# Gate and up projections by one level of Strassen's algorithm, with a ring of four weight slots

## What was changed

For each quarter and sequence, the 512 x 512 x 512 products of gate and of up are cut into 2 x 2 blocks of 256, and seven block products are made from sums of blocks in place of eight (the Winograd form). A block product is 12 multiplies of 256 columns. The four sums of weight blocks and the four of rows are made in float32 by GpSimd before the split into high and low parts, so seven parts are split where there were four. The results are put together from PSUM: ScalarE copies two of them aside, VectorE and GpSimd add. Weights come in chunks of 512 KB, in a ring of four slots of 14 x 256 columns (gate, up, down, gate ...). TensorE's order is now up of step i, gate of step i+1, down of step i, with two sets of four PSUM banks in turn. In place of the gate after the last step, the key and the first two query projections of the attention run. The rows of a sequence for the FFN are normed and mixed one HGRN step later than before, those of the last sequence in the first two FFN steps. The down projection is as before.

Sizes, and which block of weights and rows and which bank each product takes:

```diff
+CH_BIG, CH_FFN, CH_ATT = 3 * D, 2 * D, U_ATT // 4
 HGRN_CHUNKS = -(-U_HGRN // CH_BIG)
+HALF, QUARTER = L // 2, L
+U_PART = 7 * HALF
+RING = 2 * U_PART
 SLOT1 = U_HGRN
...
+W_COLS = 4 * RING
+W_HGRN = W_COLS - U_HGRN
+FIRST_FFN = HGRN_CHUNKS
+FIRST_ATT_CHUNK = FIRST_FFN + 6 * NQ
+N_CHUNKS = FIRST_ATT_CHUNK + 4 * (NKV + 1)
+PRODUCTS = ((0, 1, 0), (3, 5, 1), (4, 4, 2), (5, 3, 3), (1, 2, 0), (6, 0, 1), (2, 6, 3))
...
+        HGRN_BANKS, ATT_BANKS, MIX_BANKS = (0, 1, 2, 3), (6, 7, 6, 7), (0, 1, 5, 3)
+        FFN_BANKS = ((4, 5, 6, 7), (0, 1, 2, 3))
```

The queue of transfers:

```diff
+            def early_chunk(k):
+                eng.wait_ge(w_lo, k - 1)
+                eng.dma_start(cols(stage, (k % 2) * CH_BIG, CH_FFN), w_in[k, :, 0:CH_FFN]).then_inc(w_half[k % 2], 16)
+            def flip_fy(b):
+                for p in range(2):
...
+                early_chunk(FIRST_FFN + b)
                 if b < B - 1:
...
+                    flip_y(b + 1, b + 1)
+                if b:
+                    flip_fy(b - 1)
+            for k in range(FIRST_FFN + B, FIRST_FFN + B + 3):
+                early_chunk(k)
+            flip_fy(B - 1)
+            for k in range(FIRST_FFN + B + 3, FIRST_ATT_CHUNK):
+                early_chunk(k)
```

TensorE:

```diff
+            def strassen(i, z, b, w_slot, banks_free, kept_sem, sum_sem, w_reads, ready):
+                free = dict(zip(range(4), banks_free))
+                for j, jy, k in PRODUCTS:
+                    first = k in free
+                    if first:
+                        for sem_, count in free.pop(k):
+                            pe.wait_ge(sem_, count)
+                    elif k < 2:
+                        pe.wait_ge(kept_sem, 2 * i + k + 1)
                     else:
...
+                        pe.wait_ge(sum_sem, w_reads)
+                    y_hi, y_lo, yo = (yT_h, yT_l, b * NC * L + jy * QUARTER) if jy < 4 else (yx_h, yx_l, b * 3 * QUARTER + (jy - 4) * QUARTER)
+                    for m in range(2):
+                        for c in range(2):
+                            wo, yc = w_slot + c * U_PART + j * HALF + m * P, slice(yo + c * HALF, yo + (c + 1) * HALF)
+                            last = mm3(bank[FFN_BANKS[z][k]][:, m * HALF:(m + 1) * HALF], cols(w_h, wo, P), cols(w_l, wo, P),
+                                       y_hi[:, yc], y_lo[:, yc], first and m == 0 and c == 0, m == 1 and c == 1 and (not first or k == 2), True)
+                    last.then_inc(ready, 1)
+            def gate(q, r):
+                i = 4 * q + r
+                if isinstance(i, int) and i == 0:
+                    free = (((u_done, NC * B), (ms_out, B)),) + ((),) * 3
+                else:
+                    free = tuple(((x_new, X_FFN + NT * (i - 2) + k + 1),) for k in range(4))
+                if isinstance(q, int) and q == 0:
+                    pe.wait_ge(fy_flipped, 128 * (r + 1))
+                pe.wait_ge(w_lo, FIRST_FFN + 6 * q + 2)
+                strassen(i, r % 2, r, ring(3 * q), free, gate_kept, gate_sum, 4 * i + 2, gate_ready)
+            def up(q, r):
+                i = 4 * q + r
+                pe.wait_ge(w_lo, FIRST_FFN + 6 * q + 4)
+                strassen(i, r % 2, r, ring(3 * q + 1), (((silu_done, 4 * i + 1),), ((gate_sum, 4 * i + 3),), (), ((gate_sum, 4 * i + 4),)),
+                         up_kept, up_sum, 5 * i + 2, up_ready)
+            def down(q, r):
+                i = 4 * q + r
+                pe.wait_ge(w_lo, FIRST_FFN + 6 * q + 6)
+                pe.wait_ge(gated_lo, 4 * i + 4)
                 for t in range(NT):
...
+                    pe.wait_ge(up_sum, 5 * i + (3, 4, 4, 5)[t])
+                    back(FFN_BANKS[r % 2][t], t, gated_h, gated_l, ring(3 * q + 2), (0, 1, 2, 3), True, True,
+                         lambda c: (c // 2 * 2 + t // 2) * QUARTER + c % 2 * HALF - t // 2 * HALF).then_inc(out_ready, 1)
+            def ffn_quarter(q):
+                for r in range(B):
+                    up(q, r)
+                    if r < B - 1:
+                        gate(q, r + 1)
+                    elif not (isinstance(q, int) and q == NQ - 1):
+                        gate(q + 1, 0)
+                    else:
+                        att_begin()
+                    down(q, r)
...
+                if isinstance(it, int) and it == 0:
+                    pe.wait_ge(x_new, X_ATT)
...
+                pe.wait_ge(w_lo, FIRST_ATT_CHUNK + 3)
+                pe.wait_ge(x_new, X_ATT - NT)
+                key(0, 5)
+                query(0, 0, 6)
+                query(0, 1, 7)
```

ScalarE (`mixed_hi` in the HGRN steps and, with `weights`, in the FFN):

```diff
+            def mixed_hi(k, dst):
+                ffn_chunk_there(act, k)
+                buf = k % 2
+                nc.scalar.activation(cols(w_h, dst, 3 * HALF), cols(stage, buf * CH_BIG + HALF, 3 * HALF), ACT.Copy, scale=S_W)
+                act.wait_ge(w_mix, 4 * mixed_before(k) + 4)
+                nc.scalar.activation(pairs(cols(w_h, dst + 3 * HALF, 4 * HALF)), mixed4, ACT.Copy, scale=S_W).then_inc(w_hi, 1)
...
+                    if c == 3 and not first:
+                        fy_hi_rows(b - 1, 0)
...
+                if not first:
+                    fy_hi_mixed(b - 1, 0)
+                    fy_hi_rows(b - 1, 1)
+                mixed_hi(b + FIRST_FFN, b * U_PART)
+                if not first:
+                    fy_hi_mixed(b - 1, 1)
...
+            def ffn_quarter(q):
+                final = isinstance(q, int) and q == NQ - 1
+                for r in range(B):
+                    nq, nr = (q, r + 1) if r < B - 1 else (q + 1, 0)
+                    more = not (final and r == B - 1)
+                    weights_early(q, r)
+                    keep_up(q, r, 0)
+                    keep_up(q, r, 1)
+                    hi(q, r, 0)
+                    hi(q, r, 3)
+                    if q_is(q, 0) and r < 2:
+                        if r == 0:
+                            fy_hi_rows(B - 1, 0)
+                    hi(q, r, 1)
+                    if more:
+                        keep_gate(nq, nr, 0)
+                    hi(q, r, 2)
+                    if more:
+                        keep_gate(nq, nr, 1)
+                        silu(nq, nr)
+                    else:
+                        rope_hi(0, 0, k_h[:, 0:L])
+                        rope_hi(1, 1, q_h[:, 0:L])
+                    if q_is(q, 0) and r == 0:
+                        fy_hi_mixed(B - 1, 0)
+                        fy_hi_rows(B - 1, 1)
+                    if q_is(q, 0) and r == 1:
+                        fy_hi_mixed(B - 1, 1)
+                    if r:
+                        weights(q, (0, 0, 1, 3)[r])
+                    if final and r:
+                        ln_hi_part(N_ATT + r - 1, r - 1)
+                    if not more:
+                        rope_hi(2, 0, q_h[:, L:2 * L])
```

VectorE (its `mixed_lo` subtracts as `mixed_hi` copies; `fy_rows` norms two row blocks, `fy_lo_rows` and `fy_lo_mixed` write the low parts of the plain and the mixed rows):

```diff
+                    if c == 3 and not first:
+                        fy_lo_rows(b - 1, 0)
...
+                    if c == 2 and not first:
+                        fy_rows(b - 1, 0)
                 make_u(3)
                 lo_u(3)
+                if not first:
+                    fy_lo_mixed(b - 1, 0)
+                    fy_rows(b - 1, 1)
                 dve.wait_ge(ms_ready, b + 1)
 
                 back_scale = (S_U * S_W) ** 2
                 nc.vector.tensor_scalar(ms[:, :], bank[4][:, 0:NT], back_scale / D, EPS * back_scale, ALU.mult, ALU.add).then_inc(ms_out, 1)
+                mixed_lo(b + FIRST_FFN, b * U_PART)
+                if not first:
+                    fy_lo_rows(b - 1, 1)
                 dve.wait_ge(rms_done, b + 1)
...
+            def gate_sums(q, r, parts):
+                i, z = 4 * q + r, FFN_BANKS[r % 2]
+                t1 = kept[:, kept_at(r, 0)]
+                if 0 in parts:
+                    dve.wait_ge(gate_ready, 7 * i + 3)
+                    dve.wait_ge(gate_kept, 2 * i + 1)
+                    nc.vector.tensor_tensor(t1, bank[z[2]][:, :], t1, ALU.add).then_inc(gate_sum, 1)
+                for part, n, k, count in ((1, 3, 3, 4), (2, 1, 1, 6), (3, 2, 3, 7)):
+                    if part in parts:
+                        dve.wait_ge(gate_sum, 4 * i + 1)
+                        dve.wait_ge(gate_ready, 7 * i + count)
+                        nc.vector.tensor_tensor(gated[:, tile(r, n)], bank[z[k]][:, :], t1, ALU.add).then_inc(gate_sum, 1)
+            def up_sums(q, r):
+                i, z = 4 * q + r, FFN_BANKS[r % 2]
+                t1, first = kept[:, kept_at(r, 0)], summed[:, 0:QUARTER]
+                s_up = PROJ * S_G
+                dve.wait_ge(up_ready, 7 * i + 3)
+                dve.wait_ge(up_kept, 2 * i + 1)
+                nc.vector.scalar_tensor_tensor(out=t1, in0=bank[z[2]][:, :], scalar=s_up, in1=t1, op0=ALU.mult, op1=ALU.add).then_inc(up_sum, 1)
+                dve.wait_ge(up_sum, 5 * i + 1)
+                dve.wait_ge(up_ready, 7 * i + 4)
+                if not (isinstance(i, int) and i == 0):
+                    dve.wait_ge(up_fix, 4 * (i - 1) + 4)
```

(159 more changed lines are left out.)

270 lines of the change are left out of this document (175 added, 95 removed).

## What the kernel has to compute

```python
def _L0_ffn_ref(x, w_gate, w_up, w_down):        # DIM_HIDDEN = 2048
    gate = jnp.einsum('bsd,hd->bsh', x, w_gate)
    up = jnp.einsum('bsd,hd->bsh', x, w_up)
    gated = jax.nn.silu(gate) * up
    return jnp.einsum('bsh,dh->bsd', gated, w_down)
...
x = x + _L0_attn_ref(_layernorm(x), Wi, Wf, Wg, g_norm_weight, Wo)
x = x + _L0_ffn_ref(_layernorm(x), w_gate, w_up, w_down)
x = x + _L1_attn_ref(_layernorm(x), Wqkv, Wo)
x = x + _L1_ffn_ref(_layernorm(x), W, b, lora_A, lora_B, gate_w, gate_b)
```

## Baseline

| | |
|---|---|
| time, median of three | 1505.23 us (1504.34 to 1508.77) |
| profiled execution: time, span, mean granted TensorE clock | 1506.65 us, 1504.8 us, 0.981 |
| TensorE busy, weight loads busy | 1422.8 us (95%), 752.7 us (50%) |
| VectorE, ScalarE, GpSimd busy | 846.3 us (56%), 562.9 us (37%), 523.1 us (35%) |
| chain that ended last, by engine | TensorE 74%, issue 10%, GpSimd 7%, VectorE 4%, ScalarE 3% |
| a VectorE product or update of 128 x 512 (L1009, L931) | 0.69 us |
| a ScalarE copy of 128 x 512 to float16 (L727), a Silu (L723) | 0.62 us, 0.60 us |
| a GpSimd add of 128 x 512 (L1265) | 1.29 us |
| a weight load (LDWEIGHTS) | 98 ns |
| split of one weight chunk in the FFN: ScalarE (L656), VectorE (L868) | 1.44 us, 1.70 us |

### Profiler output for the unedited kernel

How to read it: one execution, slowest core, us unless ns; L and a number is a source line. 1 busy time by engine, 2 the same in 40 slices (tenths; PEclk the granted TensorE clock), 3 DMA queues, 4 the chain that set the end, 5 groups by cost and what they waited for, 6 DMA issues and landing times.

```text
span 1504.8 us, 27923 instructions
## 1 busy us (share of the span) xinstructions
PE 1422.8 (95%) x9088; PEld 752.7 (50%) x9088; DVE 846.3 (56%) x1501; ACT 562.9 (37%) x1159; POOL 523.1 (35%) x422
## 2 busy tenths in 40 slices
PE   5898988999999999999989999999999999998878
PEld 3343433444444444444455565666666656655434
DVE  6778763233323333454767566666666666787663
ACT  4354322221222222222445454454454454444200
POOL 1232310000000000000566666666666666655250
PEclk9999998999999999999999999999999999999989
DMA  6233211000010000121266445545545545455422
GB/s 240 49 77 73 53 29 64 21 21 21 21 42 21 21 21 25 34 66 46 53 120 116 93 97 114 108 98 115 108 98 115 106 100 110 85 119 110 80 61 84
DMA packets 312313, 114.17 MB, mean 76 GB/s; under 512 B 302416, under 2 KB 302416, under 8 KB 312272
## 3 DMA queue, kind: packets, MB, share of 16 engines
q1 hardware_dynamic: 312272, 113.66, 34.1%
HBM read 34.97 MB, written 4.19 MB: 26 GB/s over the span
## 4 chain that ended last, share of the span: by engine, by line
PE 74%; issue 10%; POOL 7%; DVE 4%; ACT 3%; DMA 1%; SPq 1%; POOLq 0%; ACTq 0%; DVEq 0%
PE bank L347 25%; PE bank L349 24%; PE bank L348 24%; POOL p_hl L1285 2%; POOL r_cos L1265 2%; SPq L294 1%; ACT y_h L665 1%; POOL ao_hl L1291 1%; POOL w_l L1271 1%; DMA stage<-w_in 1%; PE bank L472 1%; ACT p_e L752 1%; POOL sig_i L1245 1%; ACT w_h L741 1%; DVE stats L877 0%
## 5 line engine op out<-in xcount | busy, mean ns | idle before, releaser
L347 PE MATMUL bank<-yT_h,w_h 128*128 (+1 forms) x1040 | 397.9, 383 | 25.9 <-DVE u L968 11.5
L348 PE MATMUL bank<-yT_l,w_h 128*128 (+1 forms) x1040 | 397.8, 382 | 0.0
L349 PE MATMUL bank<-yT_h,w_l 128*128 (+1 forms) x1040 | 397.2, 382 | 0.0
L1285 POOL TENSOR_TENSOR p_hl<-p_e,p_hl 128x512 f16<-128x512 f32 (+1 forms) x128 | 177.0, 1404 | 180.0 <-ACT p_hl L761 179.9
L1237 POOL TENSOR_TENSOR rstd<-var,minus_half 128x4 f32<-128x4 f32 x16 | 18.1, 1129 | 534.9 <-DVE var L885 534.7
L347 PEld LDWEIGHTS bank<-yT_h,w_h 128*128 (+1 forms) x1040 | 102.3, 98 | 148.9 <-DVE u L968 13.5
L931 DVE SCALAR_TENSOR_TENSOR x<-bank,x 128x512 f32 (+1 forms) x128 | 88.3, 690 | 142.0 <-PE bank L349 141.8
L349 PEld LDWEIGHTS bank<-yT_h,w_l 128*128 (+1 forms) x1040 | 102.5, 99 | 123.5 <-issue 3.9
L752 ACT ACTIVATE p_e<-bank,sneg 128x512 f32<-128x512 f32 (+3 forms) x256 | 131.3, 524 | 83.5 <-DVE sneg L1047 83.5
L1009 DVE SCALAR_TENSOR_TENSOR gated<-bank,silu_g 128x512 f32<-128x512 f32 x64 | 44.2, 691 | 206.6 <-PE bank L349 206.3
L348 PEld LDWEIGHTS bank<-yT_l,w_h 128*128 (+1 forms) x1040 | 102.4, 98 | 112.0 <-issue 2.8
(11 more groups left out here) (122 smaller groups left out, 2790.5 us busy)
## 6 DMA issues: line engine op xcount, KB each, us to landing
stage<-w_in SPq DMA_DIRECT2D x21, 768.0 KB, 4.3
stage<-w_in SPq DMA_DIRECT2D x20, 640.0 KB, 5.0
out<-x SPq DMA_DIRECT2D x4, 1024.0 KB, 4.3
x<-x_in SPq DMA_DIRECT2D x3, 1024.0 KB, 8.8
pT<-p_hl SPq DMA_TRANSPOSE x128, 3.7
x<-x_in SPq DMA_DIRECT2D x4, 256.0 KB, 3.7
aoT<-ao_hl SPq DMA_TRANSPOSE x64, 3.4
yT_h<-y_h SPq DMA_TRANSPOSE x60, 2.5
```

Source lines behind the costliest of these rows:

```text
L347: nc.tensor.matmul(dst, ah, bh, start=first, stop=False)
L348: nc.tensor.matmul(dst, ah, bl, start=False, stop=False)
L349: return nc.tensor.matmul(dst, al, bh, start=False, stop=last)
L1285: nc.gpsimd.tensor_tensor(pair[:, :, 1, :], p_e[:, e + lo:e + hi].rearrange("p (k c) -> p k c", c=P), pair[:, :, 0, :], ALU.subtract).then ...
```

## A guess before measuring

TensorE was taken as the bound where the change acts (232 to 700 us), if other engines keep up. The terms summed as 1505 - 41 - 10 - 3 + 6 + 2 = 1459 us; predicted 1458 us, range 1443 to 1482.

## On the chip

Slower: a run takes 0.73% more time than it did.

The changed kernel takes 1517.43 us (median of five, 1515.23 to 1519.87), the kernel before 1506.94 us beside it: ratio 1.0073, 95% interval 1.0055 to 1.0091. It is slower by 0.7%. The forecast was 1458 us, faster.

A forecast was written before the change was run, and what follows sets the result against it.

The forecast's parts named there:

- The multiplies give 41 us; the half pitch hides the weight load: FFN gate and up: 2,688 multiplies of 256 columns replace 1,536 of 512, 331 us become 290, weight load still hidden.
- The rival named in the prediction: FFN gate and up: each 256-column multiply 25 ns above half pitch, 67 us back, time 1526 us; slower given 0.04.
- The HGRN stage pays 6 us, 2 for each of three full steps: HGRN steps: weight mixing, row mixing and splits of 7 parts stand between the scan's pieces, costing +6 us.
- At the seam into the FFN about 10 us go: Entry to the FFN: first gates need only chunks and rows of earlier steps, so about -10 us.
- the forecast's terms: First gate to first score product: multiplies -41, FFN seam -10, attention seam -3, first FFN step and chunk arrivals +2 us.
- The wait of 9.5 us: Entry to the FFN: TensorE's wait for a Silu behind a weight chunk queued behind transposes, within the -10 us.
- At the seam into the attention 3 us go: Entry to the attention: key and query projections ahead of the last down projection hide their rotation; 3.6 us wait goes, net -3.
- First FFN step and chunk arrivals, 2 us: Start of the FFN: the first step and the arrival of weight chunks cost +2 us.

## Review

### Why the prediction was wrong

The measured time is 1517 us, the forecast was 1458. The kernel became slower because preparing the operands of the seven products made the three full HGRN steps ahead of the FFN 33 us longer (170.4 us in place of 137.0), and that, with new waits at the seams, ate all of the 39 us that the multiplies gave.

- **"The multiplies give 41 us; the half pitch hides the weight load": right.** From one down projection to the next an FFN step now takes 28.70 us where it was 31.15; over 16 steps that is 39 us. 256-column multiplies start 0.109 us apart, a little over half of the 0.216 us of 512 columns, and TensorE is busy 382.8 of 383 us in the steady FFN. The rival named in the prediction, 25 ns more for each of these multiplies, did not happen.
- **"The HGRN stage pays 6 us, 2 for each of three full steps": this step failed.** The three steps paid 33 us. (The first gate starts 36 us later than before; the other 3 us lie ahead of these steps, where two runs with the same code began them at 69.2 and 71.2 us, so they are not counted.) I had priced the new operations by their count, and not by where they stand in three in-order streams.
    - The order, about 16 us of it. At the end of steps 1 and 2 VectorE's update of x, which frees TensorE's bank, stood behind the split of a weight chunk, that on ScalarE behind a copy into a row buffer, and that behind four transposes of 1.2 to 1.3 us each which still read it. TensorE waited 12.7 and 12.3 us and restarted at half clock. With the update alone moved ahead of the split the kernel took 1498.4 us, 19 us less, and the three steps 154.8 us in place of 170.4.
    - The amount of work, up to 20 us. With that order mended, and every row operation and weight sum cut to 8 columns, the three steps took 135.1 us, about as before the change (137.0), and the kernel 1458.0 us against 1485.4. VectorE was already busy 36 of 47 us in such a step. Part of this is that VectorE's old operations ran slower beside GpSimd: between these two runs three of its groups with unchanged shapes fell by 10.5 us of busy time together. The sums on GpSimd alone, cut to 8 columns in the changed kernel's own order, gave 5 to 6 us.
- **"At the seam into the FFN about 10 us go": they came back elsewhere.** From the first gate to the attention's first score product the kernel gained 30 us, where the forecast's terms make 52 and the multiplies alone gave 39. The wait of 9.5 us went as described. One of 9.6 us stood in its place, and one of 4.1 us behind it: ScalarE's copies of the first products stood behind the same row copy and a copy of the rows' sums, then behind a weight chunk queued after transposes. With the rows' second half moved behind the first gate and the chunks ahead of the transposes, 8.9 us came back.
- **"At the seam into the attention 3 us go": wrong in sign.** The stretch from the first score product to the first output product takes 69.7 us in place of 64.3, and TensorE waits 5.3 us ahead of it in place of 3.6. VectorE's update of x stood behind a layer norm's low parts, and the weight chunk behind eight transposes. With both moved, the time fell by 4.1 us, and the wait of 5.3 us to 0.8, but the next one grew from 4.9 to 7.6. What sets that one is open.
- **"First FFN step and chunk arrivals, 2 us": mis-sized in the first step.** The waits of 9.6 and 4.1 us just named lie there. After that step, from 290 to 700 us, TensorE waited once, for 0.2 us.

What stays open: how much of the last 20 us in the HGRN steps is work that the change added, since the run that took it away removed the old rows' split too. Moving one more piece of the rows' work behind the first scan gave between 0.5 and 2.3 us, so some of it may still be order. Also untried is a second row buffer in place of a new order.

### What to carry to other kernels

A saving on the bounding engine is paid out only if the work that buys it finds free time where it is put. Follow each new operation in its engine's stream, and ask what stands behind it and what it waits for, above all a buffer that a transfer still reads. Put what frees the bounding engine (here the update that empties a bank) ahead of preparation that is needed a step later; here that alone was worth 19 us. And look at the stage that takes up the preparation: 36 of 47 us busy on a helper engine, in a chain of short hand-overs, is no free time.

### What the runs showed of the hardware

Some of VectorE's operations became slower when GpSimd had more to do, with shape unchanged: the product `sig_o` from 924 ns on average before the change to 1495 after it, the difference `u_l` from 693 to 907 ns. Both read two operands from SBUF. With GpSimd's sums cut to 8 columns they took 1194 and 693 ns. The product `u`, which reads one operand from PSUM, took 751 ns in all three. The Trainium skill, "SBUF — State Buffer", section "Who interferes with whom", says that a VectorE operation with both inputs in SBUF contends with GpSimd's reads for a shared port, held for the whole instruction, and that one with at most one SBUF input outside the two-port modes does not. By that rule these rows agree. The norm of the rows, `y_full`, reads one tensor from SBUF and slowed too, from 544 ns before to 818 and back to 542 with the small sums; in which mode it runs no row shows, so it does not test the rule. I had priced GpSimd's sums as free for VectorE.

Single operations show it best. In the run with all row operations at 8 columns, a VectorE difference of 8 columns took 1.17 us when it began just behind a GpSimd operation, and ended when that ended. One of the same form took 0.16 us alone:

```profile
106.47 1.36 POOL L1606 TENSOR_TENSOR g_sq<-g_sq 128x512 f32<-128x512 f32 x1 [1.69 <-ACT g_sq L805]
106.68 1.17 DVE L1126 TENSOR_TENSOR y_l<-y_full,y_h 128x8 f16<-128x8 f32 x1
...
113.32 0.16 DVE L1131 TENSOR_TENSOR y_l<-y_full,y_h 128x8 f16<-128x8 f32 x1
```

A wait of 12 us costs more than its length, though not by much. These windows of the kernel after (columns as above) lie in the wait at the end of HGRN step 1, in the multiplies behind it, and in those behind the wait at the end of step 2:

```profile
124.20:132.20 8.00, 0.00 (x0) 0.00 (x0) 3.62 (x4) 2.52 (x3) 0.74 (x2) 0.50 0.04 9
132.30:137.50 5.20, 5.20 (x13) 1.97 (x14) 5.12 (x15) 1.06 (x1) 2.16 (x4) 0.50 0.00 0
195.00:199.00 4.00, 4.00 (x10) 1.37 (x11) 4.00 (x8) 1.06 (x1) 2.12 (x3) 0.50 0.02 4
```

TensorE had stood idle since 119.6 us. The granted clock was at the lower level (1.2 of 2.4 GHz) from about 124 us to the end of this wait, and for some 5 us behind it; behind the second wait it was there for 4 us. There the multiplies started 0.43 us apart in place of 0.216, so that about 2.5 and 2 us were lost on top of the waits (an estimate from these rows). The mean granted clock of steps 1 and 2, 0.90 and 0.88 where it was 1.00, says more than that: most of the low stretch lies in the wait itself, where it costs nothing.
